# Graph attention layer: four heads' context shares are folded by products and turned together, and one group of transposes stands behind the score products

### What does this kernel compute?

```python
n = h.shape[0]                                    # 4096 rows, D_MODEL = 256, N_HEADS = 8, D_K = 32
mask = adj.astype(jnp.float32) + jnp.eye(n)
q = (h @ Wq.T + bq).reshape(n, N_HEADS, D_K)      # k and v alike
scores = jnp.einsum('nhd,mhd->hnm', q, k) / jnp.sqrt(jnp.float32(D_K))
scores = jnp.where(mask[None, :, :] == 0, jnp.float32(-1000000000.0), scores)
attn = jax.nn.softmax(scores, axis=-1)
ctx = jnp.einsum('hnm,mhd->nhd', attn, v).reshape(n, D_MODEL)
h1 = _layer_norm(h + ctx @ Wo.T + bo, ln1_g, ln1_b)
h2 = _layer_norm(h1 + jax.nn.relu(h1 @ W1.T + b1) @ W2.T + b2, ln2_g, ln2_b)
```

### What does the change do?

The four shares of a head are no longer turned in each step. `copy_ctx` keeps the context of each of four units in a buffer of its own; after the fourth, `fold` multiplies each with `fold_ones` (128 x 32, built from the identity by one reduction), which adds the four shares and puts each head into a strip of its own of one bank. `copy_folded` brings that to SBUF, `turn_folded` transposes it one step later, and `normalize` multiplies it by the inverse sums straight from PSUM. `add_tiles` and its semaphore are gone, and two more steps run out at the end (one on TensorE, one on VectorE). `bias_v` shares the memory of `ctx_cols`. In TensorE's order, `turn(v, 1, 0)` stands behind `score(v + 1, 2, 0)` and `score(v + 1, 2, 1)`, where it stood ahead of them; in VectorE's, `invert_sums` stands ahead of `copy_ctx`. The allocation of the new buffers and semaphores is left out of the diff.

```diff
@@ -660,8 +665,14 @@
                             pe.wait_ge(dve_copied, dve_copies_of(u, k))
                         elif there(u):
                             pe.wait_ge(act_copied, act_copies_of(u, k, f))
-                    elif before + FILLS_OF_STEP == SUMS_FILL and v > 1:
-                        pe.wait_ge(summed, v - 1)
+                    elif before + FILLS_OF_STEP == SUMS_FILL:
+
+
+                        pair, step = divmod(v - 1, GROUP)
+                        if step == 0 and pair > 0:
+                            pe.wait_ge(fold_copied, pair)
+                        elif step == 1 and pair > 0:
+                            pe.wait_ge(normed, pair)
                     elif before + FILLS_OF_STEP == WEIGHED_FILL and v > 0:
                         pe.wait_ge(ctx_copied, v)
 
@@ -699,27 +710,39 @@
                                 start=(c == 0), stop=(c == CHUNKS - 1), tile_position=(0, j * DK))
                     last.then_inc(weighed, 1)
 
-                def turn_sums(v):
-
-                    if not there(v - 1):
+                def fold(v):
+
+                    if v == 0 or v % GROUP != 0:
                         return
                     wait_for_bank(v, SUMS_FILL)
                     pe.wait_ge(ctx_copied, v)
+                    if v == GROUP:
+                        pe.wait_ge(fold_ones_ready, 1)
+                    for h in range(GROUP):
+                        last = nc.tensor.matmul(bank_of(v, SUMS_FILL)[h * DK:(h + 1) * DK, 0:PAIRED * P],
+                                                fold_ones[:, :], ctx_cols[:, h, :],
+                                                start=True, stop=True, tile_position=(0, h * DK))
+                    last.then_inc(folded, 1)
+
+                def turn_folded(v):
+                    if v < GROUP or v % GROUP != 1:
+                        return
+                    wait_for_bank(v, SUMS_FILL)
+                    pe.wait_ge(fold_copied, v // GROUP)
                     for s in range(PAIRED):
                         last = nc.tensor.transpose(bank_of(v, SUMS_FILL)[:, s * P:(s + 1) * P],
-                                                   ctx_cols[:, s * P:(s + 1) * P], ident[:, :])
+                                                   folded_sb[:, s * P:(s + 1) * P], ident[:, :])
                     last.then_inc(ctx_turned, 1)
 
 
                 front_tensor(pe, score)
-                for v in range(UNITS + 1):
+                for v in range(UNITS + 2):
                     score(v + 1, 1, 0)
                     score(v + 1, 1, 1)
                     turn(v, 0, 0, 1, 2, 3)
-                    turn(v, 1, 0)
                     score(v + 1, 2, 0)
                     score(v + 1, 2, 1)
-                    turn(v, 1, 1, 2, 3)
+                    turn(v, 1, 0, 1, 2, 3)
                     turn(v, 2, 0)
                     score(v + 1, 3, 0)
                     score(v + 1, 3, 1)
@@ -727,7 +750,8 @@
                     turn(v, 3, 0, 1, 2, 3)
                     score(v + 2, 0, 0)
                     score(v + 2, 0, 1)
-                    turn_sums(v)
+                    turn_folded(v)
+                    fold(v)
                     weigh(v)
 
             @block.scalar
@@ -819,49 +843,53 @@
                     if not there(v):
                         return
                     dve.wait_ge(sum_found, v + 1)
-                    nc.vector.reciprocal(inv_sum[:, :, v % GROUP], row_sum[:, :]).then_inc(inv_ready, 1)
+                    nc.vector.reciprocal(inv_sum[:, v // GROUP % 2, :, v % GROUP], row_sum[:, :]).then_inc(inv_ready, 1)
 
                 def copy_ctx(v):
                     if not there(v):
                         return
                     dve.wait_ge(weighed, v + 1)
-                    nc.vector.tensor_copy(ctx_cols[:, :], bank_of(v, WEIGHED_FILL)[:, 0:PAIRED * P]).then_inc(ctx_copied, 1)
-
-                def add_tiles(v):
-
-                    if not there(v):
-                        return
-                    dve.wait_ge(ctx_turned, v + 1)
-                    pair, head = divmod(v, GROUP)
-                    if pair > 1 and head == 0:
+                    nc.vector.tensor_copy(ctx_cols[:, v % GROUP, :], bank_of(v, WEIGHED_FILL)[:, 0:PAIRED * P]
+                                          ).then_inc(ctx_copied, 1)
+
+                def copy_folded(v):
+
+                    if v < GROUP or v % GROUP != 0:
+                        return
+                    dve.wait_ge(folded, v // GROUP)
+                    if v > GROUP:
+                        dve.wait_ge(ctx_turned, v // GROUP - 1)
+                    nc.vector.tensor_copy(folded_sb[:, :], bank_of(v, SUMS_FILL)[:, 0:PAIRED * P]).then_inc(fold_copied, 1)
+
+                def normalize(v):
+
+                    if v < GROUP or v % GROUP != 1:
+                        return
+                    pair = v // GROUP - 1
+                    dve.wait_ge(ctx_turned, pair + 1)
+                    dve.wait_ge(inv_ready, GROUP * (pair + 1))
+                    if pair > 1:
                         dve.wait_ge(ctx_stored[pair % 2], 16 * PAIRED * (pair // 2))
-                    nc.vector.tensor_reduce(ctx_rows[pair % 2][:, :, head, :],
-                                            bank_of(v + 1, SUMS_FILL)[:, 0:PAIRED * P].rearrange(
-                                                "p (s j d) -> p s d j", s=PAIRED, j=SUB),
-                                            AX.X, ALU.add).then_inc(summed, 1)
-
-                def normalize(v):
-
-                    if not there(v) or v % GROUP != GROUP - 1:
-                        return
-                    dve.wait_ge(summed, v + 1)
-                    dve.wait_ge(inv_ready, v + 1)
-                    rows = ctx_rows[v // GROUP % 2]
-                    nc.vector.tensor_tensor(rows[:, :, :, :], rows[:, :, :, :],
-                                            inv_sum[:, :, :].unsqueeze(3).to_broadcast([P, PAIRED, GROUP, DK]),
-                                            ALU.mult).then_inc(normed, 1)
-
+                    nc.vector.tensor_tensor(ctx_rows[pair % 2][:, :, :, :],
+                                            bank_of(v, SUMS_FILL)[:, 0:PAIRED * P].rearrange(
+                                                "p (s h d) -> p s h d", s=PAIRED, h=GROUP),
+                                            inv_sum[:, pair % 2, :, :].unsqueeze(3).to_broadcast(
+                                                [P, PAIRED, GROUP, DK]), ALU.mult).then_inc(normed, 1)
+
+                dve.wait_ge(ident_ready, 1)
+                nc.vector.tensor_reduce(fold_ones[:, :], ident[:, :].rearrange("p (j d) -> p d j", j=SUB),
+                                        AX.X, ALU.add).then_inc(fold_ones_ready, 1)
                 front_vector(dve, mask_scores, find_max)
-                for v in range(UNITS + 2):
+                for v in range(UNITS + 3):
                     mask_scores(v + 1, 0, 1)
-                    add_tiles(v - 2)
-                    normalize(v - 2)
+                    copy_folded(v - 1)
+                    normalize(v - 1)
                     add_sums(v - 1)
+                    invert_sums(v - 1)
                     copy_ctx(v - 1)
                     mask_scores(v + 1, 1, 0)
                     mask_scores(v + 1, 1, 1)
                     copy(v, 0)
-                    invert_sums(v - 1)
                     mask_scores(v + 1, 2, 0)
                     mask_scores(v + 1, 2, 1)
                     copy(v, 1)
```

More of the change, by code:

```diff
@@ L154, in build_gnn_layer @@
             row_sum = sb("row_sum", [P, PAIRED])
-            inv_sum = sb("inv_sum", [P, PAIRED, GROUP])
-            ctx_cols = sb("ctx_cols", [P, PAIRED * P])
+            inv_sum = sb("inv_sum", [P, 2, PAIRED, GROUP])
+            ctx_cols = sb("ctx_cols", [P, GROUP, PAIRED * P])
+            folded_sb = sb("folded_sb", [P, PAIRED * P])
+            fold_ones = sb("fold_ones", [P, DK])
             ctx_rows = [sb(f"ctx_rows_sb{i}", [P, PAIRED, GROUP, DK]) for i in range(2)]
@@ L173, in build_gnn_layer @@
             ctx_copied = sem("ctx_copied")
+            fold_ones_ready = sem("fold_ones_ready")
+            folded = sem("folded")
+            fold_copied = sem("fold_copied")
             ctx_turned = sem("ctx_turned_b")
-            summed = sem("summed")
             sum_found = sem("sum_found")
@@ L210, in build_gnn_layer @@
             bias_q = sb("bias_q", [P, KB])
-            bias_v = sb("bias_v", [P, 2, D])
+            bias_v = ctx_cols[:, 0:2, :]
             X_PARTS = ((0, 0), (1, 0), (0, 1), (1, 1), (0, PARTS), (1, PARTS), (0, PARTS + 1), (1, PARTS + 1))
```

### What did one profiled run look like?

One profiled execution on the slowest core, in us unless ns is written; L12 is line 12 of the kernel. 1 busy time (PEld: TensorE's weight loads), 2 busy tenths in 40 slices (PEclk: granted clock), 3 DMA queues, 4 the chain that ended last, 5 costly groups with the idle time before them and its releaser, 6 DMA issues. The chain is left out here.

```text
span 2280.3 us, 50408 instructions
## 1 busy us (share of the span) xinstructions
PE 2244.7 (98%) x19968; PEld 1766.3 (77%) x19968; DVE 1863.3 (82%) x3776; ACT 1923.8 (84%) x2724; POOL 1009.8 (44%) x592
## 2 busy tenths in 40 slices
PE   8999999999999999999999999999999999899997
PEld 4688888888888888888888888888888888667665
DVE  4788888988888888888888988888898888645544
ACT  4499999999999999999999999999999999822221
POOL 6175555555555555555555555555555551000000
PEclk9999999999999999999999999999999999999999
DMA  9632222222222222276222222222222220301110
GB/s 310 225 116 83 86 83 85 78 83 82 80 86 84 82 82 87 78 181 171 87 87 87 87 87 87 87 84 88 82 80 84 82 82 27 98 21 53 56 38 19
DMA packets 152279, 208.80 MB, mean 92 GB/s; under 512 B 16880, under 2 KB 77296, under 8 KB 151280
## 3 DMA queue, kind: packets, MB, share of 16 engines
q1 hardware_dynamic: 151120, 201.39, 29.7%
q0 software_dynamic: 928, 4.19, 0.5%
HBM read 178.26 MB, written 23.07 MB: 88 GB/s over the span
## 5 line engine op out<-in xcount | busy, mean ns | idle before, releaser
L118 POOL TENSOR_SCALAR mask<-adj_part 128x512 bf16<-128x512 int32 x504 | 967.5, 1925 | 877.9 <-DMA adj_part<-in_adj 679.9
L784 DVE CUSTOM_DVE_ANT_0 exps<-score_ps,mask 128x1024 f32<-128x1024 f32 x1024 | 1220.8, 1220 | 39.9 <-PE score_ps L643 26.9
L757 ACT ACTIVATE exps<-exps,neg_max 128x2048 f32<-128x2048 f32 x512 | 1020.4, 1997 | 3.3 <-DVE neg_max L795 3.3
L679 PEld LDWEIGHTS turn_ps<-ident,exps 128*128 128x128 f32 x8192 | 917.5, 140 | 54.4 <-ACT exps L757 2.3
L679 PE MATMUL turn_ps<-ident,exps 128*128 128x128 f32 x8192 | 956.8, 272 | 2.8 <-ACT turned_sb L745 2.5
L745 ACT ACTIVATE turned_sb<-turn_ps 128x512 f32<-128x512 f32 x1536 | 830.8, 597 | 77.5 <-PE turn_ps L679 65.9
L643 PE MATMUL score_ps<-k_stack,q_stack 128*128 128x512 f32 x2048 | 611.1, 420 | 1.5 <-DVE part_max L784 1.5
L695 PE MATMUL turn_ps<-turned_sb,v_sb 128*32 128x256 f32 x8192 | 468.6, 381 | 0.0
L643 PEld LDWEIGHTS score_ps<-k_stack,q_stack 128*128 128x128 f32 x2048 | 336.7, 189 | 117.0 <-issue 53.4
L695 PEld LDWEIGHTS turn_ps<-turned_sb,v_sb 128*32 128x32 f32 x8192 | 253.1, 110 | 175.3 <-issue 21.1
L807 DVE COPY turned_sb<-turn_ps 128x512 f32<-128x512 f32 x512 | 351.2, 686 | 7.5 <-PE turn_ps L679 7.5
(11 more groups left out here) (57 smaller groups left out, 666.8 us busy)
## 6 DMA issues: line engine op xcount, KB each, us to landing
adj_part<-in_adj SPq DMA_DIRECT2D x496, 256.0 KB, 2.8
q_stack<-q_halves SPq DMA_DIRECT2D x256, 64.0 KB, 2.3
q_halves<-turned_sb SPq DMA_DIRECT2D x16, 512.0 KB, 4.7
k_stack<-k_halves SPq DMA_DIRECT2D x16, 512.0 KB, 8.5
exps<-in_x_T SPq DMA_DIRECT2D x8, 512.0 KB, 11.7
k_stack<-exps SPq DMA_DIRECT2D x32, 128.0 KB, 6.2
k_halves<-turned_sb SPq DMA_DIRECT2D x8, 512.0 KB, 5.3
ctx_rows<-ctx_rows_sb SPq DMA_DIRECT2D x64, 64.0 KB, 2.5
```

The costliest lines, as they stand in the source:

```text
L118: nc.gpsimd.tensor_scalar(mask[buf][:, c * CONV:(c + 1) * CONV], adj_part[c % 2][:, :], 0.0, MASKED, ALU.is_equal, ALU.mult).then_inc(adj_ ...
L679: last = nc.tensor.transpose(bank_of(v, FILLS * k + f)[:, j * P:(j + 1) * P], part[:, kt * P:(kt + 1) * P], ident[:, :])
L757: nc.scalar.activation(exps[s][:, cols], exps[s][:, cols], ACT.Exp, bias=neg_max[:, b, s:s + 1], scale=1.0, accum_out=half_sums[:, b, half ...
L784: nc.vector.tensor_tensor_reduce(out=exps[s][:, part_of(u, k)], in0=score_ps[s][:, :], in1=mask[u // GROUP % 2 * PAIRED + s][:, k * WIDE:( ...
```

### How fast was the old version?

| | before |
|---|---|
| time, median of 3 | 2282.34 us (2282.15 to 2283.8) |
| profiled execution, its own time | 2282.16 us |
| its span | 2280.3 us |
| TensorE matmul busy | 2244.7 us (98%) |
| ScalarE busy | 1923.8 us (84%) |
| VectorE busy | 1863.3 us (82%) |
| granted TensorE clock | 0.996 of full speed |
| transposes of exponents, L679 | 956.8 us, 8192 matmuls |
| weighting, L695 | 468.6 us, 8192 matmuls |
| ScalarE copies of fills, L745 | 830.8 us; idle before them 77.5 us, 65.9 us of it ended by TensorE's L679 |

### What was predicted before the run?

TensorE was taken to bound the stage, looped with ScalarE: 1.0 us longer, less 0.1 to 0.4 slack and 0.17 saved, gives 0.45 to 0.7 us a unit, 58 to 90 us over 128 units; 2356 us predicted, range 2310 to 2382.

### Faster or slower?

Slower: a run takes 4.0% more time than it did.

The changed kernel takes 2373.2 us (median of 4 runs, 2372.39 to 2378.84), the kernel before beside it 2282.24 us. The ratio is 1.0402, 95% interval 1.0384 to 1.042: 91 us more, or 0.71 us for each of the 128 units. The profiled execution, whose rows are shown here, is the one of 2378.84 us; its span is 2377.0 us, at a granted clock of 0.994. Some 5 us of its distance to the profiled execution of before lie ahead of the units: its first exponent transpose starts at 109.5 us, the other's at 104.5.

What follows compares the result with a forecast made beforehand.

Steps and rivals of the forecast that it cites:

- TensorE sets the pace before, at 14.75 us a unit: Attention stage: TensorE bounds it, one unit taking 14.75 us between first exponent transposes, with no gap of its own.
- The fill ends 1.0 us later, and ScalarE had hardly any slack: turn(v,1,0) behind four score products: about 1.0 us later; it ended at 608.28, ScalarE took up its copy at about 608.4.
- Only that copy frees the bank for fill (2,1), so the loop through both engines becomes longer than TensorE's own work: TensorE-ScalarE-TensorE loop: the copy of fill (1,1) frees the bank for turn(v,2,1); the loop gets 1.0 us longer before deductions.
- Slack of 0.1 to 0.4 us: TensorE-ScalarE loop: 0.1 to 0.4 us of slack is deducted from the 1.0 us lengthening.
- The folding saves 0.17 us a unit: TensorE: 0.31 us turn of sums now once in four units, plus one 0.23 us round; mean 0.14 us, saving 0.17.
- VectorE's lighter work gives nothing back: VectorE has over a microsecond of room at its context copy; losing its per-unit reduction gives nothing, as it sets no loop.
- The two last steps cost a microsecond or two: End of the attention units: the two added last steps were put at a microsecond or two.

### Why was the prediction right in direction and mechanism, and 17 us short?

The main cause, stated outright: moving fill (1,0), the four transposes of `turn(v, 1, 0)`, behind the second pair of score products costs about 97 us. It makes a loop through TensorE and ScalarE longer than TensorE's own work in a unit, so that TensorE stands still 0.57 us once a unit, and a unit takes 15.47 us where it took 14.75. With that order alone put into the kernel before, it took 2378.46 us where the kernel before took 2281.43 (ratio 1.0429); with the old order put back into the changed kernel, it took 2277.97 us (ratio 0.9979).

- *TensorE sets the pace before, at 14.75 us a unit.* Right. With the old order, in the kernel before and with the folding, TensorE's matmuls have no wait for another engine between 300 and 1900 us, and work taken off TensorE shortens the unit: one that neither folds nor turns takes 14.55 us.
- *The fill ends 1.0 us later, and ScalarE had hardly any slack.* Right. The fill stands 1.07 us later. ScalarE took up its copy without any wait before, 2.43 us after the unit's first transpose (605.93 to 608.36, which is 606.73 + 2.23 - 0.60, the start of the last of four copies of 0.60 us); now it stands still 0.83 us ahead of it and takes it up at 3.37 us (618.83 to 622.20), 0.94 us later, and the exponent and the copy of fill (1,1) behind it shift with it.
- *Only that copy frees the bank for fill (2,1), so the loop through both engines becomes longer than TensorE's own work.* Right. TensorE waits 0.57 us before that fill in each unit. With half of the exponent between the two copies left out, so that it took 1.14 us and not 2.00, the changed kernel took 2273.23 us; with an equal part of an exponent outside the loop left out, it took 2376.17 us. With the fill moved only half as far a plain unit took 14.80 us, not 15.31, and the kernel 0.9% more than the kernel before, not 4.0%.
- *Slack of 0.1 to 0.4 us.* Right. The new order alone gave units of 15.53 us, so the loop of the kernel before was 15.53 - 1.07 = 14.46 us beside units of 14.75: a slack of about 0.3 us. The rows show where it lay: 1.07 - 0.94 = 0.13 us at ScalarE's copy, and 0.20 us at the bank, where TensorE started fill (2,1) 0.33 us after the end of the copy of fill (1,1) (611.43 to 611.76) and now starts it 0.13 us after (625.28 to 625.41). The order thus costs 15.53 - 14.75 = 0.78 us a unit.
- *The folding saves 0.17 us a unit.* This is the step that failed, a term that was mis-sized. The sum allowed a saving of 0.31 us for each turn of sums that falls away, and put a fold at 0.23 us. Measured with the old order, a turn that falls away saves 0.20 us and a fold costs 0.44 us, so the saving is 0.035 us a unit, 5 us in all. With the new order, where the loop sets the pace, it is 15.53 - 15.47 = 0.06 us a unit, 7 us. For the turn, the distance from its start to the weighting's was taken for its price, but two transposes at the pace of the exponents' (16 in 1.66 us, 609.03 to 610.69) take 0.21 us of the 0.31; the other 0.1 us is a gap ahead of the weighting that is nearly as long without the turn: the weighting starts 1.09 us after the start of the score products where it follows them directly, and the turn 1.01 us after it. For the fold, 64 matmul records of a weighting run were read as 16 rounds of four products; they are 32 products, 8 rounds, of 0.45 us each.
- *VectorE's lighter work gives nothing back.* Nothing speaks against it, though no run takes VectorE's work off alone: its busy time fell from 1863.3 to 1842.2 us, and TensorE's own turns and folds account for the 0.035 us a unit that the folding gains with the old order.
- *The two last steps cost a microsecond or two.* It was less: from the last exponent transpose to the first of the next part 8.8 us passed before (1986.4 to 1995.2) and 9.3 us after (2081.7 to 2091.0), 0.5 us more.

The predicted middle, 2356 us, held a loss of 74 us against 91 measured. The saving was put too high by 0.11 us a unit (0.17 - 0.06, as measured with the new order) to 0.135 us (0.17 - 0.035, with the old), 14 to 17 us in 128 units: all or most of the difference.

The Trainium skill, page Perfetto Trace Analysis, section Optimization Strategy, says that a gap repeating on the engine that should be saturated can mean that there is too little PSUM for the next tile. The trace of the changed kernel has such a gap: the list of waits has it 104 times between 300 and 1900 us, never over 0.6 us, and what ends it is the copy that frees a bank.

```profile
PE turn_ps L690 <- ACT turned_sb L769: 59.4, 104, 0.6
```

Whether a fifth bank for the fills would hide it was not tried. The same page, section Optimizing Scalar/DVE Operations, says that where ScalarE isn't saturated but causes bubbles on another engine, breaking up its instructions may let work finish sooner. The run with a shorter exponent in the loop shows that less of it between the two copies brings the time back, but it left half of that exponent out; splitting it and taking the second half behind the copy was not tried.

### What carries over to other kernels?

Before moving an instruction in an in-order queue, follow what waits for it through the other engine and back, add up that loop, and compare it with the busiest engine's own work in a period. Here two engines at 98% and 84% busy had a loop slack of about 0.3 us, so a move by 1.07 us cost 0.78 us a unit, though it added no work. To find out whether an instruction is in such a loop, shorten it, and then shorten an equal one elsewhere on the same engine. And size a part that falls away by the same neighbours' starts with and without it, not by its own row.

### What did the runs show of the hardware?

- One product of float32 operands appears as two matmul records: the fold's four products have 8 records, the weighting's 32 have 64. Four such products in the four column strips take 0.46 us start to start (643.75 to 644.21), as much as a round of the weighting run.
- A weighting run starts 1.09 us after the start of four records of score products when it follows them directly (643.94 to 645.03), and 1.32 us when a turn of two transposes lies between (628.41 to 629.73). So two transposes with a row of 0.38 us cost 0.23 us at that place, and 0.20 to 0.22 us a unit (14.75 or 14.77 against 14.55 us with the old order, 15.53 against 15.31 us with the new).
- Where products with 32 columns of weights (a fold or a weighting run) follow matmuls with 128, some 0.1 us passes. The first weight load of such a run starts no earlier than its product (616.06 for both in the kernel before), where the one of a run of transposes starts 0.23 us ahead of it (605.70 and 605.93); a fold behind score products starts as late as a weighting there, 1.10 us after them (612.67 to 613.77), and the weighting behind a fold pays no such gap: its first weight load starts 0.22 us ahead of it (614.01 and 614.23). The list of waits puts the gap down to ScalarE's last copy where no turn lies between, but a fold does not wait for that copy in the program and starts as late.
